# A vision block on one core: the last steps' v tokens ahead of their gates, and the first convolution blocks between the last turns of the gates

## The chip, the cores and the metric

One core of one Trainium2 chip runs the kernel. The metric is the device time in microseconds (us) of one execution, the median over several. All data are float32. The engines are PE (TensorE, matmuls and the turning of tiles by an identity matrix), DVE (VectorE), ACT (ScalarE), POOL (GpSimd) and SP (SyncE, which here only issues DMAs). Each engine runs its own list of instructions in order; semaphores order them against each other.

## The reference, cut to what matters

```python
h = patches(x) @ proj_w.T + proj_b            # 64 images, 36 patches each, D = 192
h = concat([cls, h]) + pos_embedding          # 37 positions per image
u = layernorm(h)
z = conv3(u @ W_lin.T + b_lin)                # 576 channels: two gates' inputs, then v; causal, 3 taps
xs, v = z[:, :384], z[:, 384:] + u
for i in range(2):                            # ORDERS
    v = v + softmax_over_channels(xs[i]) * causal_conv(filter[i], v)
h = h + v + v @ W_out.T + b_out
h = h + tree_ffn(layernorm(h))                # 21 nodes, 11 levels, gelu coefficients
```

## The kernel before, in words

The 64 x 36 patch rows are cut into 19 tiles of 126 rows (a 127th row carries position 0). Tiles go in steps of four: step 0 has tiles 0 to 3, step 4, the last (`LAST`), only 16 to 18. Two tiles are a pair and hold seven images.

**First half, token rows on partitions.** Per step: PE embeds a tile (L1066), DVE adds positions and takes moments (L785, L787), POOL makes `rstd` (L580, L583), DVE normalises into `u` (L797). PE turns `u` by pairs (`turn`, L1079, L1083) and ACT copies it into `uTA` and `uTB` (L646, L647). Then five channel chunks follow, one "event" each: PE projects (`in_project`, L1100), ACT applies the last tap (`last_tap`, L662), DVE the first two (`first_taps`, L811, L814), POOL corrects the first positions (L610). Chunks 0 to 2 hold the inputs of the two gates, chunks 3 and 4 hold v and the node scores. An event of steps 0 to 3 is 504 columns wide, of the last step 288.

**Back to tokens.** When a step's chunks are there, PE turns each tile back: `turn_gates` (three matmuls, L1115) and `turn_v` (L1125, L1127). For the gates DVE takes maxima (L819), ACT exponentials with sums (L681), DVE reciprocals (L831), and POOL multiplies (L599), or DVE itself for the last three tiles (L895). For v, DVE copies the scores (L825) and adds `u` (`v_tokens`, L771). Both land in `stage`, which has four slots, tile t in slot t mod 4. A slot is free for tile t when the DMA that wrote its last pair to memory has landed (`slot_free`, semaphore `written`). Tiles 12 to 15 and 18 use a spare buffer in `xbuf`.

**Through memory.** SP writes rows to DRAM (L390) and reads them back with images along the free axis into `VG` (L402). Pairs 0 to 4 (tiles 0 to 9) go as whole rows, `token_rows`; from tile 10 on, v and gates go apart, `v_rows` and `gate_rows`. SP's list is one queue of waits and DMAs, written out by hand, and the gates of tiles 12 to 15 go by POOL's queue.

**Second half.** After a warm-up matmul (L1050) the convolution runs: per order eight blocks of 16 matmuls (L1201) of v with a Toeplitz matrix, each followed on DVE by a multiplication with the gate and an addition (`gating`). The first six blocks are gated for the first 42 images while the last ones are still being fetched (`EARLY`, semaphores `part_gated`, `g_mid`), and for the rest when `g_in` and `pool_in` say that they are there. Block n needs block n - 8's bank, and a block of the second order the sums of the first. Two more warm-up matmuls, then PE turns v (L1222), ACT and DVE copy it (L721, L959), and projection, node tree and feed-forward part follow to the end.

The order of the first half is set by the loops over `(g, c)`, step and chunk, that each engine runs with the same index: `back` says which tiles' gates belong to a place, `V_AT` moves v of tile 12 on, `order` lets the last step begin with chunks 3 and 4, `ahead` lets PE project one event ahead from step 3 on.

## Time and profile before

| | us |
|---|---|
| median of 3 runs (186.69 to 188.89) | 187.22 |
| the profiled execution | 187.22 |
| its span, first to last instruction | 184.8 |
| PE busy in it | 167.0 (90%) |
| DVE busy in it | 127.9 (69%) |
| ACT, POOL busy in it | 77.8, 54.7 |

The span is measured between instructions; 2.4 us of the execution's time lie around it. A share of 90% for PE is a mean over stages: it is busy nearly throughout up to 80 us, has gaps from 80 to 113 us, and is busy again behind that.

### The profile page before, as it was taken

Reading aid. Unit: us, or ns where it says so; the run is one execution under the profiler, and the core shown is the slowest. Engines: PE = TensorE matmul, PEld = TensorE weight load, DVE = VectorE, ACT = ScalarE, POOL = GpSimd, SP = SyncE. Lnnn points to the kernel's source line nnn. Section 1 sums busy time; section 2 is a strip of 40 time slices with the busy share of each in tenths; the row PEclk is TensorE's granted clock in tenths of the full one; section 3 lists DMA queues with packets and bytes.
Section 4 is the critical chain, followed back from the end, with each engine's and each line's share of the span. In section 5 each row is a group of like instructions: output and inputs, shape, how many; then the busy total and the mean of one; then the engine's idle time right before and its main releaser. Section 6 shows DMA issues by size and latency. Waiting matters only on the chain.

```text
span 184.8 us, 2956 instructions
## 1 busy us (share of the span) xinstructions
PE 167.0 (90%) x932; PEld 135.4 (73%) x932; DVE 127.9 (69%) x378; ACT 77.8 (42%) x212; POOL 54.7 (30%) x101
## 2 busy tenths in 40 slices
PE   6699969999999999999976769999999989969992
PEld 2599846775777767754545656999999778959991
DVE  4274725665688859867998955887997657867641
ACT  2100021237975596467592653000000078897431
POOL 7602020004103354336567492400000004335200
PEclk9999999999999999999999966999999999999999
DMA  6999768987771248424856978592000000000544
GB/s 198 344 386 404 279 142 184 174 163 198 208 240 45 65 153 245 127 36 149 228 135 206 219 219 253 165 181 52 0 5 0 0 0 2 4 0 0 119 140 150
DMA packets 19622, 26.88 MB, mean 145 GB/s; under 512 B 5370, under 2 KB 14562, under 8 KB 19275
## 3 DMA queue, kind: packets, MB, share of 16 engines
q1 hardware_dynamic: 18808, 24.59, 47.5%
q0 software_dynamic: 656, 1.73, 3.6%
q10 hardware_dynamic: 144, 0.39, 0.8%
q8 instruction: 7, 0.11, 0.3%
q14 instruction: 7, 0.06, 0.1%
HBM read 19.39 MB, written 7.31 MB: 145 GB/s over the span
## 4 chain that ended last, share of the span: by engine, by line
PE 72%; ACT 9%; DVE 7%; issue 4%; DMA 3%; POOL 2%; SPq 1%; DVEq 0%; ACTq 0%; POOLq 0%
PE bank L1201 18%; PE bank L1066 17%; PE bank L1100 16%; ACT zc L721 4%; DMA xbuf<-in_xT 3%; PE bank L1261 3%; PE bank L1115 3%; PE bank L1235 3%; PE bank L1236 2%; PE bank L1260 2%; PE bank L1050 2%; DVE zc L811 2%; DVE nmax L819 1%; ACT stage L681 1%; DVE zc L814 1%
## 5 line engine op out<-in xcount | busy, mean ns | idle before, releaser
L1201 PEld LDWEIGHTS bank<-VG,toep_sb 111*111 111x111 f32 x256 | 31.6, 181 | 2.3 <-issue 1.4
L1201 PE MATMUL bank<-VG,toep_sb 111*111 111x128 f32 (+1 forms) x256 | 32.6, 292 | 0.0
L721 ACT COPY zc<-bank 64x144 f32<-64x144 f32 (+1 forms) x51 | 13.3, 262 | 35.9 <-PE bank L1222 34.8
L1100 PE MATMUL bank<-uTA,wlinA_sb 128*128 128x504 f32 (+5 forms) x50 | 23.7, 556 | 1.0 <-ACT uTB L647 0.7
L662 ACT ACTIVATE zc<-bank,convw_sb 128x504 f32<-128x504 f32 (+5 forms) x25 | 18.2, 734 | 14.5 <-PE bank L1100 14.5
L1100 PE MATMUL bank<-uTB,wlinB_sb 128*128 128x504 f32 (+5 forms) x50 | 23.4, 549 | 0.0
L811 DVE SCALAR_TENSOR_TENSOR zc<-bank,convw_sb,zc 128x490 f32<-128x490 f32 (+3 forms) x25 | 16.9, 678 | 8.2 <-ACT zc L662 8.2
L1066 PE MATMUL bank<-wproj_sb,VG 128*127 128x192 f32 x120 | 21.0, 327 | 0.5 <-DVE h L771 0.4
L1066 PEld LDWEIGHTS bank<-wproj_sb,VG 128*127 128x127 f32 x120 | 19.6, 189 | 2.3 <-issue 2.3
L1066 PE MATMUL bank<-wproj_sb,xbuf 128*127 128x192 f32 x108 | 19.6, 331 | 1.6 <-DMA wproj_sb<-in_wproj 0.8
L1066 PEld LDWEIGHTS bank<-wproj_sb,xbuf 128*127 128x127 f32 x108 | 17.7, 191 | 3.8 <-issue 1.5
L599 POOL TENSOR_SCALAR stage<-stage,rsum 127x192 f32<-127x192 f32 x24 | 18.1, 768 | 6.7 <-DVE rsum L831 6.7
L814 DVE SCALAR_TENSOR_TENSOR zc<-bank,convw_sb,zc 128x476 f32<-128x476 f32 (+3 forms) x25 | 16.8, 670 | 0.9
L681 ACT ACTIVATE stage<-bank,nmax 127x192 f32<-127x192 f32 x28 | 11.5, 418 | 13.1 <-DVE nmax L819 13.0
L1100 PEld LDWEIGHTS bank<-uTB,wlinB_sb 128*128 128x128 f32 (+1 forms) x50 | 9.1, 182 | 10.2 <-issue 9.6
L631 POOL TENSOR_SCALAR vareps<-mv 127x2 f32<-127x2 f32 (+1 forms) x10 | 2.4, 240 | 44.3 <-DVE mv L974 37.8
L771 DVE TENSOR_TENSOR zc<-bank,VG 111x512 f32<-111x512 f32 (+4 forms) x23 | 12.1, 524 | 4.1 <-PE bank L1201 3.9
L1115 PE MATMUL bank<-ident_sb,zc 128*127 128x128 f32 x57 | 10.4, 305 | 3.8 <-ACT stage L681 2.1
L771 DVE TENSOR_TENSOR h<-bank,h 127x384 f32<-127x384 f32 (+1 forms) x14 | 7.3, 527 | 9.4 <-PE bank L1236 6.3
L1115 PEld LDWEIGHTS bank<-ident_sb,zc 128*127 128x127 f32 x57 | 8.9, 211 | 6.3 <-issue 4.0
L610 POOL TENSOR_TENSOR zc<-zc,kz 128x28 f32<-128x28 f32 (+3 forms) x25 | 5.6, 233 | 26.3 <-DVE zc L811 26.3
L1235 PE MATMUL bank<-woutA_sb,zc 128*127 128x214 f32 x38 | 10.5, 358 | 2.9 <-ACT zc L721 1.6
(112 smaller groups left out, 276.7 us busy)
## 6 DMA issues: line engine op xcount, KB each, us to landing
VG<-in_xT SPq DMA_DIRECT2D x10, 381.0 KB, 8.3
xbuf<-in_xT SPq DMA_DIRECT2D x8, 381.0 KB, 16.3
token_rows<-stage SPq DMA_DIRECT2D x5, 567.0 KB
VG<-token_rows SPq DMA_DIRECT2D x15, 189.0 KB
toep_sb<-filter_rows SPq DMA_DIRECT2D x3, 660.8 KB
out_rows<-h SPq DMA_DIRECT2D x9, 189.0 KB
toep_sb<-filter_rows SPq DMA_DIRECT2D x3, 327.8 KB
strip_sb<-filter_rows SPq DMA_DIRECT2D x3, 327.8 KB
```

Of the source, the lines that this page charges most:

```text
L599: ins = nc.gpsimd.tensor_scalar(s, s, rsum[:, t, i:i + 1], None, ALU.mult)
L662: nc.scalar.activation(zc[0:m, g % 2, ch, cols], z_bank(n)[0:m, cols], ACT.Identity, bias=convw_sb[0:m, ch, 3:4], scale=convw_sb[0:m, ch, ...
L681: nc.scalar.activation(gates(t)[:, :, i, :], xs_bank(t)[0:ROWS, i * D:(i + 1) * D].rearrange("p (g d) -> p g d", g=GROUPS), ACT.Exp, bias= ...
L721: nc.scalar.copy(to, src[:, :, 1:]).then_inc(vT_copied, 1)
L771: return nc.vector.tensor_tensor(o, a, b, op)
L811: nc.vector.scalar_tensor_tensor(dst[:, :, 1:], src[:, :, 0:PATCHES - 1], convw_sb[0:m, ch, 1:2], dst[:, :, 1:], ALU.mult, ALU.add).then_i ...
L814: nc.vector.scalar_tensor_tensor(dst[:, :, 2:], src[:, :, 0:PATCHES - 2], convw_sb[0:m, ch, 0:1], dst[:, :, 2:], ALU.mult, ALU.add).then_i ...
L1066: ins = mm(tok_bank(t)[0:ROWS, 0:D], images(t)[:, c * ROWS:(c + 1) * ROWS], wproj_sb[:, c, :], start=(c == 0), stop=(c == KCH - 1))
L1100: ins = mm(z_bank(n)[0:m, cols], w[0:rows, c0:c0 + m], src[0:rows, g % 2, cols], start=a, stop=not a)
L1115: ins = nc.tensor.transpose(xs_bank(t)[0:ROWS, c * 128:(c + 1) * 128], zc[:, g % 2, c, rows_of(t)], ident_sb[:, :])
L1201: ins = mm(y_block(n)[:, :, j:j + wide], toep[i][:, d, :], V3[:, :, d:d + wide], start=True, stop=True)
L1235: mm(dst, vTA[s % 2][:, cols], woutA_sb[:, :], start=True, stop=False)
```

## The change

**Order of events.** `EVENTS` lists 25 events: steps 0 to 2 as before, then chunks 3 and 4 of step 3, chunks 3 and 4 of step 4, then chunks 0 to 2 of step 3 and chunks 0 to 2 of step 4. Both odd turns of `u` and the normalising of tiles 16 to 18 move up to the first of these places, and POOL's `rstd` of step 4 further up.

**Order of tiles.** v of tiles 8 to 15 comes two tiles per event, that of tiles 16 to 18 at the event behind; gates come as dictionaries (`GATES_AT`, `EXPS_AT`, `SUMS_AT`).

**SP's list.** v of tiles 10 and 11 is written, waited for and read at once; then v of 12 to 15, the rows of the fifth pair (tiles 8 and 9), v of 16 to 18, and their reads; all gates behind. The gates of tiles 12 to 15 leave POOL's queue for SP's.

**PE.** The gates of tiles 15 to 18 are turned from the first matmul of the convolution on, with halves of its first two blocks between them. The warm-up matmul ahead of the convolution is gone, one of the two behind it too. The banks of the blocks are renumbered.

**Buffers.** Slots of tiles 16 and 17 move to `wproj_sb`. Clearing `vTB` moves from DVE to POOL.

```diff
+        EVENTS = ([(g, c) for g in range(LAST - 1) for c in range(len(ZCH))]
+                  + [(g, c) for g in (LAST - 1, LAST) for c in (3, 4)] + [(g, c) for g in (LAST - 1, LAST) for c in range(3)])
+
+        GATES_AT = {(g + 1, c): [STEPS[g][k] for k in ks] for g in range(LAST - 1) for c, ks in ((1, [0]), (2, [1]), (3, [2, 3]))}
+        GATES_AT.update({(LAST, 2): [12], (LAST, 3): [13], (LAST, 4): [14]})
+        GATES_AT.update({(LAST + 1, c): [15 + c] for c in range(4)})
+        V_AT = {at_: ts for at_, ts in GATES_AT.items() if at_[0] < LAST - 1}
+        V_AT.update({(LAST - 1, c): [8 + 2 * c, 9 + 2 * c] for c in range(4)})
+        V_AT[LAST - 1, 4] = STEPS[LAST]
...
+        def normalised_at(g, c):
+            if (g, c) == (LAST - 2, 4):
+                return STEPS[LAST]
+            return at(g + 1, 2 * c - 2) + at(g + 1, 2 * c - 1) if c and g < LAST - 1 else []
...
         def slot_free(queue, t):
-            if t // BATCH == LAST - 1 or t == TILES - 1:
+            if t >= SPARE:
 
                 queue.wait_ge(tok_ready, TILES)
             elif t >= BATCH:
-                p = (t - BATCH * (1 if t < 3 * BATCH else 2)) // 2
+                p = (t - BATCH) // 2
                 queue.wait_ge(written[p], 16)
...
-        Y_BANKS = [0, 1, 4, 5, 7, 2, 3, 6]
+        Y_BANKS = [1, 2, 5, 4, 0, 7, 3, 6]
...
+            image = [t // 2 * PAIR_IMAGES for t in (SPLIT, SPARE, SPARE + 2, DVE_SCALES)] + [IMAGES]
+            sp.wait_ge(vtok_ready, SPARE)
+            to_memory(sp, v_rows, SPLIT, 2, 0, v_written[0])
+            sp.wait_ge(v_written[0], 16)
+            from_memory(sp, v_rows, image[0], PAIR_IMAGES, 0, v_in)
+            sp.wait_ge(vtok_ready, DVE_SCALES)
+            to_memory(sp, v_rows, SPARE, BATCH, 0, v_written[1])
+            write_pair(sp, SPLIT // 2 - 1)
+            sp.wait_ge(vtok_ready, TILES)
+            to_memory(sp, v_rows, DVE_SCALES, 2, 0, v_written[2])
+            to_memory(sp, v_rows, TILES - 1, 1, 0, v_written[2])
+            sp.wait_ge(v_written[1], 16)
+            from_memory(sp, v_rows, image[1], 2 * PAIR_IMAGES, 0, v_in)
             read_pair(sp, SPLIT // 2 - 1)
...
+            sp.wait_ge(v_written[2], 16 * 2)
+            from_memory(sp, v_rows, image[3], IMAGES - image[3], 0, v_in)
+            sp.wait_ge(gate_ready, SPARE)
+            to_memory(sp, gate_rows, SPLIT, 2, D, g_written[0])
...
+            RSQRT_AT = {(1, 4): 3, (LAST - 2, 3): LAST}
...
+            for k in range(2):
+                nc.gpsimd.memset(vTB[k][64:128, :], 0.0).then_inc(vTB_ready, 1)
...
-            warm_up(WARM_MOVE, rewarm)
-            pe.wait_ge(pairs_in, PAIRS_IN)
-            pe.wait_ge(v_in, 16 * GROUPS * 3)
+            node_sums()
+
+            BETWEEN = {(0, 0): [15], (0, 4): [16], (1, 0): [17], (1, 4): [18]}
...
                     for j in range(BLK):
+                        for t in BETWEEN.get((n, j), []):
+                            turn_gates(t)
+                        if n == 0 and j == 0:
+                            pe.wait_ge(vtok_ready, TILES)
+                            pe.wait_ge(pairs_in, PAIRS_IN)
+                            pe.wait_ge(v_in, 16 * GROUPS * V_READS)
...
-            warm_up(2, rewarm, into=Y_BANKS[0])
+            warm_up(1, rewarm, into=Y_BANKS[0])
```

Three places show how the instructions move. PE, where the convolution begins, before (three matmuls of `ident_sb` and `zc` are one tile's gates, those of `woutT_sb` the node sums, `toep_sb` the convolution):

```order
L1115 MATMUL bank<-ident_sb,zc 127x128 x6
L1136 MATMUL bank<-wlinA_sb,woutT_sb 128x22
L1137 MATMUL bank<-wlinB_sb,woutT_sb 128x22
L1136 MATMUL bank<-wlinA_sb,woutT_sb 65x22
L1137 MATMUL bank<-wlinB_sb,woutT_sb 65x22
L1115 MATMUL bank<-ident_sb,zc 127x128 x9
L1050 MATMUL bank<-wproj_sb 128x512
L1201 MATMUL bank<-VG,toep_sb 111x64x2 x7
```

and now:

```order
L1173 MATMUL bank<-wlinB_sb,woutT_sb 65x22
L1151 MATMUL bank<-ident_sb,zc 127x128 x3
L1241 MATMUL bank<-VG,toep_sb 111x64x2 x4
L1151 MATMUL bank<-ident_sb,zc 127x128 x3
L1241 MATMUL bank<-VG,toep_sb 111x64x2 x3
L1241 MATMUL bank<-VG,toep_sb 111x64
L1151 MATMUL bank<-ident_sb,zc 127x128 x3
L1241 MATMUL bank<-VG,toep_sb 111x64x2 x4
L1151 MATMUL bank<-ident_sb,zc 127x128 x3
```

Nine turning matmuls (tiles 16 to 18) and a warm-up stood in one row ahead of the first convolution matmul; now three (tile 15) do, and the nine stand inside the first two blocks.

DVE at the start of step 3, before, with what each row waits for (`zc` rows are the two taps of an event, `u` the normalising, `scores` and `stage` one tile's v):

```order
L814 SCALAR_TENSOR_TENSOR zc<-bank,convw_sb,zc 64x14x34 [waits tap1_ready]
L831 RECIPROCAL rsum<-esum 127x2 [waits exp_ready] x2
L811 SCALAR_TENSOR_TENSOR zc<-bank,convw_sb,zc 128x14x35 [waits tap2_ready]
L814 SCALAR_TENSOR_TENSOR zc<-bank,convw_sb,zc 128x14x34 [waits tap1_ready]
L811 SCALAR_TENSOR_TENSOR zc<-bank,convw_sb,zc 128x14x35 [waits tap2_ready]
L814 SCALAR_TENSOR_TENSOR zc<-bank,convw_sb,zc 128x14x34 [waits tap1_ready]
L797 TENSOR_SCALAR u<-h,mv,rstd 127x192 [waits rstd_ready,vtok_ready] x2
L819 TENSOR_REDUCE nmax<-bank 127x2 [waits xs_ready]
L825 COPY scores<-bank 127x21 [waits written2,v_ready]
L771 TENSOR_TENSOR stage<-bank,u 127x3x64
```

and now, from the row behind that first one:

```order
L837 TENSOR_SCALAR u<-h,mv,rstd 127x192 [waits rstd_ready,vtok_ready] x3
L872 RECIPROCAL rsum<-esum 127x2 [waits exp_ready] x2
L852 SCALAR_TENSOR_TENSOR zc<-bank,convw_sb,zc 128x14x35 [waits tap2_ready]
L855 SCALAR_TENSOR_TENSOR zc<-bank,convw_sb,zc 128x14x34 [waits tap1_ready]
L866 COPY scores<-bank 127x21 [waits written2,v_ready]
L811 TENSOR_TENSOR stage<-bank,u 127x3x64
...
L852 SCALAR_TENSOR_TENSOR zc<-bank,convw_sb,zc 64x14x35 [waits tap2_ready]
L855 SCALAR_TENSOR_TENSOR zc<-bank,convw_sb,zc 64x14x34 [waits tap1_ready]
L860 TENSOR_REDUCE nmax<-bank 127x2 [waits xs_ready]
L866 COPY scores<-bank 127x21 [waits written3,v_ready]
L811 TENSOR_TENSOR stage<-bank,u 127x192
```

Three normalisings now stand ahead of the two reciprocals (tiles 6 and 7), and v of tile 10, the first row that waits for `written3`, comes after two events of step 3 in place of four.

SP, from the read of the fourth pair on, before:

```order
L402 DMA VG<-token_rows 36x7x192 x3
L390 DMA token_rows<-stage 126x2x576
L390 DMA v_rows<-stage 126x2x192
L402 DMA VG<-token_rows 36x7x192 x3
L390 DMA v_rows<-xbuf 126x4x192
L402 DMA VG<-v_rows 36x7x64 x3
L390 DMA v_rows<-stage 126x2x192
L390 DMA v_rows<-xbuf 36x192
L390 DMA gate_rows<-stage 126x2x384
L402 DMA VG<-v_rows 36x14x64 x3
L402 DMA VG<-v_rows 36x8x64 x3
L402 DMA VG<-gate_rows 36x7x128 x3
```

and now:

```order
L424 DMA VG<-token_rows 36x7x192 x3
L412 DMA v_rows<-stage 126x2x192
L424 DMA VG<-v_rows 36x7x64 x3
L412 DMA v_rows<-xbuf 126x4x192
L412 DMA token_rows<-stage 126x2x576
L412 DMA v_rows<-wproj_sb 126x2x192
L412 DMA v_rows<-xbuf 36x192
L424 DMA VG<-v_rows 36x14x64 x3
L424 DMA VG<-token_rows 36x7x192 x3
L424 DMA VG<-v_rows 36x8x64 x3
L412 DMA gate_rows<-stage 126x2x384
L424 DMA VG<-gate_rows 36x7x128 x3
```

The write of a pair of gates no longer stands ahead of the last six v reads, and the three reads of the fifth pair's rows now stand between them.

## Rows read from the trace of the kernel before

**Rows 1.** Chain that ended last, pieces of 87 to 148 us: start, us, what
```profile
87.30 0.33 PE bank L1115 x3
...
111.70 1.71 PE bank L1050 x2
113.41 32.48 PE bank L1201 x256
145.88 1.72 PE bank L1050 x4
```

**Rows 2.** Windows: each engine's busy us (instructions), granted clock, DMA share, GB/s
```profile
104.00:107.65 3.65, 2.33 (x17) 1.81 (x15) 3.43 (x10) 3.24 (x15) 3.17 (x6) 1.00 0.91 275
107.65:111.06 3.41, 1.99 (x7) 1.73 (x8) 1.53 (x6) 1.38 (x7) 3.04 (x5) 0.50 0.74 176
111.06:114.47 3.41, 3.41 (x11) 2.02 (x11) 2.04 (x7) 1.23 (x6) 1.08 (x2) 0.50 0.79 226
114.47:118.00 3.53, 3.53 (x30) 3.42 (x30) 2.49 (x8) 0.59 (x4) 0.48 (x1) 1.00 0.69 245
```

**Rows 3.** Timeline of SP, 88 to 120 us: start, us, line, DMA, count
```profile
89.00 0.31 SPq L390 DMA_DIRECT2D token_rows<-stage  x1
92.91 1.19 SPq L402 DMA_DIRECT2D VG<-token_rows  x3
...
101.03 0.32 SPq L390 DMA_DIRECT2D v_rows<-xbuf  x1
...
103.65 0.47 SPq L390 DMA_DIRECT2D v_rows<-stage  x1
104.16 0.66 SPq L390 DMA_DIRECT2D v_rows<-xbuf  x1
104.86 0.83 SPq L390 DMA_DIRECT2D gate_rows<-stage  x1
106.36 4.19 SPq L402 DMA_DIRECT2D VG<-v_rows  x6
...
116.28 0.41 SPq L390 DMA_DIRECT2D gate_rows<-xbuf  x1
119.31 0.75 SPq L402 DMA_DIRECT2D VG<-gate_rows  x2
```

**Rows 4.** Timeline of DVE, pieces of 85 to 128 us
```profile
85.15 0.21 DVE L831 RECIPROCAL rsum<-esum 127x2 f32<-127x2 f32 x2
...
88.41 0.68 DVE L797 TENSOR_SCALAR u<-h,mv,rstd 127x192 f32<-127x192 f32 x2
89.01 0.54 DVE L819 TENSOR_REDUCE nmax<-bank 127x2 f32<-127x384 f32 x1
89.47 0.17 DVE L825 COPY scores<-bank 127x21 f32<-127x21 f32 x1
...
89.82 0.71 DVE L811 SCALAR_TENSOR_TENSOR zc<-bank,convw_sb,zc 128x490 f32<-128x490 f32 x1
...
97.11 0.48 DVE L811 SCALAR_TENSOR_TENSOR zc<-bank,convw_sb,zc 128x280 f32<-128x280 f32 x1
...
102.61 0.55 DVE L819 TENSOR_REDUCE nmax<-bank 127x2 f32<-127x384 f32 x1
...
127.27 0.34 DVE L771 TENSOR_TENSOR zc<-bank,VG 111x176 f32<-111x176 f32 x1 [0.20 <-DMA VG<-gate_rows]
```

**Rows 5.** Timeline of POOL and of ACT, 84 to 91 us
```profile
85.96 3.01 POOL L599 TENSOR_SCALAR stage<-stage,rsum 127x192 f32<-127x192 f32 x4
...
90.02 0.37 ACT L646 COPY uTA<-bank 128x253 f32<-128x253 f32 x1 [1.91 <-PE bank L1083]
```

**Rows 6.** Timeline of DVE, 146 to 149 us
```profile
146.34 0.39 DVE L771 TENSOR_TENSOR toep_sb<-VG,zc 111x224 f32<-111x224 f32 x1
...
147.14 0.46 DVE L771 TENSOR_TENSOR toep_sb<-VG,zc 111x288 f32<-111x288 f32 x1
148.02 0.99 DVE L959 COPY zc<-bank 64x144 f32<-64x144 f32 x3 [0.43 <-PE bank L1222]
```

More of the change, by code:

```diff
@@ L301, in pairs_of, with event @@
             return list(range(STEPS[g][0] // 2, STEPS[g][-1] // 2 + 1))
-        def order(g, k):
-            return (k + 3) % len(ZCH) if g == LAST else k
+        def event(g, c):
+            return EVENTS[len(ZCH) * g + c]
+        GATES_IN = [max(n for n, (s, ch) in enumerate(EVENTS) if s == g and ch <= 2) + 1 for g in range(LAST + 1)]
+        V_IN = [max(n for n, (s, ch) in enumerate(EVENTS) if s == g and ch >= 3) + 1 for g in range(LAST + 1)]
         def projected(ch):
@@ L520, in _ @@
                 sp.dma_start(dst, src).then_inc(w_late, 16)
-            for p in range(SPLIT // 2):
+            for p in range(SPLIT // 2 - 1):
                 write_pair(sp, p)
@@ L604, in position_0 @@
                 n = len(ZCH) * g + c
-                ch, (cols, imgs) = order(g, c), columns(g)
+                s, ch = event(g, c)
+                cols, imgs = columns(s)
                 m = ZCH[ch][1]
@@ L655, in last_tap @@
                 n = len(ZCH) * g + c
-                ch, (cols, _) = order(g, c), columns(g)
+                s, ch = event(g, c)
+                cols, _ = columns(s)
                 m = projected(ch)
                 act.wait_ge(z_ready, n + 1)
-                if g >= 2 and c == 0:
-                    act.wait_ge(v_ready, STEPS[g - 1][0])
-                nc.scalar.activation(zc[0:m, g % 2, ch, cols], z_bank(n)[0:m, cols], ACT.Identity,
+                if s >= 2 and ch in (0, 3):
+                    act.wait_ge(xs_ready if ch == 0 else v_ready, STEPS[s - 1][0])
+                nc.scalar.activation(zc[0:m, s % 2, ch, cols], z_bank(n)[0:m, cols], ACT.Identity,
                                      bias=convw_sb[0:m, ch, 3:4], scale=convw_sb[0:m, ch, 2:3]).then_inc(tap2_ready, 1)
@@ L698, in _ @@
                         last_tap(g, c)
-                    for p in turned_in(g + 1, c):
+                    for p in turned_at(g, c):
                         u_evac(p)
@@ L702, in _ @@
                         blocks(n)
-                    for t in back(g - 1, c - 1 if len(STEPS) - 2 <= g < len(STEPS) else c):
+                    for t in EXPS_AT.get((g, c), []):
                         exponentials(t)
@@ L801, in first_taps @@
                 n = len(ZCH) * g + c
-                ch, (cols, imgs) = order(g, c), columns(g)
+                s, ch = event(g, c)
+                cols, imgs = columns(s)
                 m = ZCH[ch][1]
-                dst = zc[0:m, g % 2, ch, 1:cols.stop].rearrange("p (b l) -> p b l", l=PATCHES)
+                dst = zc[0:m, s % 2, ch, 1:cols.stop].rearrange("p (b l) -> p b l", l=PATCHES)
                 src = z_bank(n)[0:m, 1:cols.stop].rearrange("p (b l) -> p b l", l=PATCHES)
@@ L911, in _ @@
             tt(woutB_sb[0:64, 128:D], woutB_sb[0:64, 128:D], ident_sb[0:64, 0:64], ALU.add).then_inc(wout_ready, 1)
-            for k in range(2):
-                nc.vector.memset(vTB[k][64:128, :], 0.0).then_inc(wout_ready, 1)
-            dve.wait_ge(wout_ready, 4)
-            for k in range(2):
-                nc.vector.memset(vTB[k][64:65, :], 1.0).then_inc(wout_ready, 1)
             nc.vector.reciprocal(spread[:, :], rstd[:, :]).then_inc(spread_ready, 1)
@@ L1088, in in_project @@
                 n = len(ZCH) * g + c
-                (c0, _), (cols, _) = ZCH[order(g, c)], columns(g)
-                m = projected(order(g, c))
+                s, ch = event(g, c)
+                (c0, _), (cols, _) = ZCH[ch], columns(s)
+                m = projected(ch)
                 if n == len(ZCH) - 1:
                     pe.wait_ge(w_centred, 4)
-                pe.wait_ge(uT_copied, 2 * (pairs_of(g)[-1] + 1))
+                pe.wait_ge(uT_copied, 2 * (pairs_of(s)[-1] + 1))
                 if n == THREE:
@@ L1099, in in_project @@
                 for w, src, rows, a in ((wlinA_sb, uTA, 128, True), (wlinB_sb, uTB, 128, False)):
-                    ins = mm(z_bank(n)[0:m, cols], w[0:rows, c0:c0 + m], src[0:rows, g % 2, cols], start=a, stop=not a)
+                    ins = mm(z_bank(n)[0:m, cols], w[0:rows, c0:c0 + m], src[0:rows, s % 2, cols], start=a, stop=not a)
                 ins.then_inc(z_ready, 1)
@@ L1158, in _ @@
                 turn(p, u_ready, uT_ready, uT_copied)
-            for g in range(len(STEPS) + 1):
+            for g in range(len(STEPS)):
                 for c in range(len(ZCH)):
```

157 lines of the change are left out of this document (79 added, 78 removed).

## The prediction

> **What bounds the kernel now.** I read the chain that ended last first, then windows over its gap, then the timelines of SP and DVE. The profiled execution took 187.22 us, the median of the runs, with a span of 184.8 and 2.4 around it, so the sum can be made against it as it stands.
>
> The chain shows that the convolution is one piece of PE, 113.41 to 145.88, and that two matmuls of warm-up take 1.71 right ahead of it and four take 1.72 behind it [rows 1]. What ends earlier or later is therefore the start of that piece, as long as DVE and the gates keep up. Two things allow the start. One is PE's own row: the turn of the last gates, then the warm-up, which ended at 113.41. The other is data: SP issued the last six v reads from 106.36 to 110.55 [rows 3]; they landed between 110.55 and the first convolution matmul. So the new order must move both, and the data are the harder part. The v of the last tile was ready when DVE began a maximum at 102.61 [rows 4]; SP came to its write at 103.65, was done with it at 104.82, issued a write of gates to 105.69, waited, and needed 4.19 for six reads [rows 3].
>
> The granted clock fell to 0.50, the lower level (1.2 GHz), at 107.65, after a stretch of 3.65 us in which PE was busy 2.33, and was back at the upper (2.4 GHz) at 114.47, after 3.41 us of unbroken work [rows 2]. So the convolution ran its first 1.06 us at half speed and lost 0.53.
>
> **The last v token.** Two events of 504 columns no longer stand ahead of it on DVE. What is late next is a buffer. Tile 10 goes into the slot of tile 6, and its v row waits until the pair of tiles 6 and 7 is in memory. That needs their gates, which POOL scales in 3.01 us [rows 5]. Their reciprocals began at 85.15 [rows 4]; now three normalisings stand ahead (two took 0.60 to the next row, so 0.9 [rows 4]), and POOL, freed of the earlier `rstd`, starts at 86.2 and ends at 89.2 (before 88.97). The write of such a pair was issued at 89.00 and its read released at 92.91, 3.9 later [rows 3]. Tile 10 cannot be stored before 93.1.
>
> DVE gets there sooner. From 85.15: normalising 0.9, reciprocals 0.16, one event of 504 columns (two rows of 0.71 [rows 4], 1.4) make 87.6. v of tiles 8 and 9 then waits for PE, which turns `u` of both pairs first. ACT took the turned pair at 90.02 [rows 5], 0.9 behind the end of the normalising at 89.09 [rows 4]; so with both pairs one behind the other v starts at 88.4, and ACT's tap of the next event, behind the same copies, ends at 89.1. That event ends at 90.5, a maximum (0.46 to the next row) at 91.0. DVE waits there 2.1 us, and all behind it.
>
> Behind 93.1 DVE has nine v tokens at 0.35 (89.47 to 89.82), two events of 288 columns at 0.97 (a row is 0.48), one of 504 at 1.4, three maxima at 0.46 and four reciprocals at 0.08 [rows 4]: 3.15 + 1.94 + 1.4 + 1.38 + 0.32 = 8.2, and some 0.3 of waits for the turns of tiles 17 and 18. The last v token is there at 101.6, **1.0 earlier**. The bounds: 3.6 to 4.3 for the write give 101.3 to 102.0; without the slot's wait it would be 99.5.
>
> **From there to the convolution.** SP writes for 1.17 as before, to 102.8. Then it waits for the write of tiles 12 to 15. It came to that late, since it waits right behind the write of tiles 10 and 11 and reads them first: about 100.6. A write took 3.03 from issue to release (116.28 to 119.31) when little was ahead, 5.33 (101.03 to 106.36) with a read of token rows ahead [rows 3]; so 103.6 to 105.9, and I take 104.0. Nine reads follow, six for 4.19 and three of token rows for 1.19 [rows 3]: 109.4. The last lands 0 to 2.7 behind its issue (110.55 to 113.22 is all that the trace allows); I take 1.8: **the convolution starts at 111.2**, 2.2 earlier; bounds 109.6 to 114.0. PE is ready: tile 15's gates follow tile 13's exponentials, at about 109.3.
>
> By the Trainium skill (DMA: Bandwidth & Descriptors, Rules for kernel authors) a DMA is issued early and its semaphore waited for late, behind other work, since the fixed part of a DMA then overlaps; the new list does the opposite at tiles 10 and 11. That page's figure for the fixed part (its section Anatomy of one DMA), about 2.0 us, in place of the 3.4 that I use for tiles 12 to 15, would as an estimate start the convolution at 109.8; the releases of 3.03 and 3.91 measured here [rows 3] speak against that.
>
> **Inside the convolution.** Three turns of gates stand in it, 0.33 each [rows 1]: +1.0. Their exponentials are a chain of ACT, DVE and PE, but a half block of about 1 us lies between two turns, and one link (maximum 0.54, exponentials 0.9) is only a little longer: 0 to 1.0, I take 0. PE does little from 106.8 to 111.2 (turns and node sums, about 1.5 us of work), less than in the stretch ahead of the fall before. I assume the clock low at the start and back at about the same time, 114.5: 3.3 us at half speed lose 1.6 in place of 0.53, **+1.1**. If it never falls, -0.5; if it falls only at the start and lasts 6.8 as before, +2.9.
>
> **Gates.** The last scaling ends about 117.2, 1.3 later than before, but DVE no longer clears `vTB`, so the first gating stays near 119. SP's four rounds of writes and reads run from 109.4 to about 125, landing 126.8, before the last of 127.27 [rows 4]. PE needs the first late part only for the ninth block, at 129.8: cover 2 us, so nothing. POOL's memsets lie beside the convolution.
>
> **Behind it.** One of two warm-ups is gone: 0.86 of 1.72 [rows 1]. The v turn needs the first part of the last gating, ready at 146.73, so PE gains 0.85; but DVE's copies need all of it (147.60) and took 0.99 from 148.02 [rows 6], so they start 0.4 earlier: **-0.5**, between -0.3 and -0.9.
>
> The sum: -2.2 + 1.0 + 1.1 - 0.5 = -0.6, so **186.6 us**. About 1% is what a measurement of this kernel can tell from no change.
>
> **Rivals.** *The data come as early as the order suggests* (A). The fourth pair's write lands early, or SP's reads run on without waits, so that the convolution starts at 109.3, near its bound. Then -4.1 + 1.0 + 1.1 - 0.5 = -2.5: 184.7. For it: nothing but DMA landings is between; against it: 3.9 us for that very write [rows 3].
>
> *The DMAs are the bound* (B). In 104 to 107.65 the DMA engines were busy 0.91 [rows 2]. The token rows of the fifth pair now share the last stretch with the v reads, and the last landing stays at 113.4: 0 + 1.0 - 0.5 = +0.5, the clock costing what it cost before: 187.7. Here the change does not do what it says.
>
> *The clock makes it slower* (C). PE stands from about 91.7 to 93.9 behind the v turn of tile 12, which waits for tile 10's slot. If the clock falls there, projections and turns to 97.4 run at half speed and the last v comes 1.0 later, the convolution at 112.2 (-1.2). Without a warm-up ahead it then begins at half speed and stays so for 6.8 us, as long as the low stretch lasted before [rows 2]: 3.4 lost in place of 0.53, +2.9. With 1.0 and -0.5: +2.2, 189.4. It decides when both low stretches come. The low stretch measured before argues for it; that PE was busy until 91.7 against the first.
> The Trainium skill (TensorE: Matmul & The Clock Gate, HAM oscillation) describes this: matmuls behind a wait for a DMA start throttled each time, and cost half of the throttled time. The trace agrees with the half: warm-up matmuls took 1.71 for two there, 1.72 for four at full clock [rows 1].
>
> **How the numbers follow.** Forecast 0.45, A 0.20, B 0.23, C 0.12. 1% of 187.22 is 1.9, so faster means below 185.3: A's 0.20 but for 0.03, and 0.05 of the forecast, whose start may be as early as 109.6: 0.22. Slower means above 189.1: C's 0.12 but for 0.02, and 0.01 of the forecast, 0.11. Within 1%: 0.67. The range leaves out half of A, below, and most of C, above, some 0.2 in all: 184.6 to 188.8.
>
> **What would show it.** Right: a DVE wait of about 2 us at the first `v` row of tile 10, released by the DMA of `token_rows`; the last v row at 101.6; SP's last v read issued near 109.4; the first convolution matmul at 111.2; PEclk 0.5 in it up to 114.5; the gap between convolution and v turn 0.9 shorter. Wrong: no such wait and a convolution at 109; a granted clock of 1.0 at its start; waits of PE for `gated` or `v_added` inside it, which would mean that the gates come too late.

## The result, and the profile after

| | before | after |
|---|---|---|
| median, runs beside each other | 187.34 us (4 runs, 186.69 to 188.89) | 190.83 us (4 runs, 190.22 to 192.0) |
| ratio, 95% interval | | 1.018 [1.010, 1.026] |
| the profiled execution, its span | 187.22, 184.8 | 192.0, 189.6 |
| convolution's first matmul to its end | 113.41 to 145.88 | 113.64 to 151.28 |

The change made the kernel slower by about 3.5 us. The prediction had 186.6, a range of 184.6 to 188.8, and 0.11 for slower. The profiled execution is 4.8 above that of before, 1.3 more than the medians show; the trace is read for where the time went, not for the last tenth. Some executions of every kernel here take a few per cent longer than the rest; medians are over all runs, ratios over the fast ones alone.

Line numbers moved: the convolution, L1201, is L1241 now, the turn of gates L1115 is L1151, SP's write L390 is L412, its read L402 L424, DVE's L771 L811. The chain that ended last, from the fourth pair's write on (start, us, what):

```profile
89.33 4.03 DMA token_rows<-stage
...
109.29 5.31 DMA gate_rows<-stage
...
115.85 4.46 DMA gate_rows<-xbuf
...
121.57 4.15 DMA gate_rows<-xbuf
...
128.55 4.19 DMA VG<-gate_rows
132.77 0.35 DVE zc L811
...
133.75 17.53 PE bank L1241 x128
```

In [rows 1] the chain went through PE's turns and its 256 matmuls in one piece. Now it goes through SP's reads and writes of gates: three waits for a write to land, a last landing, and only then the second half of the convolution. SP's timeline:

```profile
94.62 0.41 SPq L412 DMA_DIRECT2D v_rows<-stage  x1
99.57 1.19 SPq L424 DMA_DIRECT2D VG<-v_rows  x3
...
104.53 1.66 SPq L424 DMA_DIRECT2D VG<-v_rows  x3
106.30 1.58 SPq L424 DMA_DIRECT2D VG<-token_rows  x3
107.97 1.27 SPq L424 DMA_DIRECT2D VG<-v_rows  x3
109.29 1.01 SPq L412 DMA_DIRECT2D gate_rows<-stage  x1
114.61 1.19 SPq L424 DMA_DIRECT2D VG<-gate_rows  x3
115.85 0.41 SPq L412 DMA_DIRECT2D gate_rows<-xbuf  x1
120.33 1.19 SPq L424 DMA_DIRECT2D VG<-gate_rows  x3
121.57 0.41 SPq L412 DMA_DIRECT2D gate_rows<-xbuf  x1
...
125.73 3.24 SPq L424 DMA_DIRECT2D VG<-gate_rows  x6
```

In [rows 3] the gates of tiles 10 and 11 were written at 104.86, ahead of the v reads. Now they are written at 109.29, and the next write waits for this one's landing and read, the third for the second's; the writes of the last three tiles (122.02 and 122.50) follow the third without a wait. PE's timeline (start, busy, line; in brackets the idle time before and its releaser; its first two rows are the same two matmuls at the lower and at the upper clock):

```profile
95.03 1.96 PE L1136 MATMUL bank<-uTA,wlinA_sb 128*128 128x504 f32 x2
...
99.11 1.04 PE L1136 MATMUL bank<-uTA,wlinA_sb 128*128 128x504 f32 x2
...
113.64 1.32 PE L1241 MATMUL bank<-VG,toep_sb 111*111 111x128 f32 x8 [2.37 <-DMA VG<-v_rows]
114.78 0.82 PE L1151 MATMUL bank<-ident_sb,zc 128*127 128x128 f32 x3
115.39 1.78 PE L1241 MATMUL bank<-VG,toep_sb 111*111 111x128 f32 x8
116.98 0.94 PE L1151 MATMUL bank<-ident_sb,zc 128*127 128x128 f32 x3
117.71 1.44 PE L1241 MATMUL bank<-VG,toep_sb 111*111 111x128 f32 x8
118.97 0.51 PE L1151 MATMUL bank<-ident_sb,zc 128*127 128x128 f32 x3
119.32 12.98 PE L1241 MATMUL bank<-VG,toep_sb 111*111 111x128 f32 x104
133.75 17.52 PE L1241 MATMUL bank<-VG,toep_sb 111*111 111x128 f32 x128 [1.45 <-DVE zc L811]
```

The convolution still starts when v has landed, now 4.4 us behind the last v read's issue (109.24). It stops for 1.45 ahead of the ninth block. DVE's timeline shows the wait for tile 10's slot, the last v row, the last scaling and the first late gating:

```profile
93.46 0.18 DVE L866 COPY scores<-bank 127x21 f32<-127x21 f32 x1 [2.66 <-DMA token_rows<-stage]
...
102.85 0.35 DVE L811 TENSOR_TENSOR xbuf<-bank,u 127x192 f32<-127x192 f32 x1
...
121.26 0.60 DVE L943 TENSOR_SCALAR xbuf<-xbuf,rsum 127x192 f32<-127x192 f32 x2
...
132.77 0.34 DVE L811 TENSOR_TENSOR zc<-bank,VG 111x176 f32<-111x176 f32 x1 [3.36 <-DMA VG<-gate_rows]
```

The first late gating, at 127.27 in [rows 4], is at 132.77. The windows (columns as in [rows 2]) show the clock (last but two), three times at 0.50:

```profile
94.17:97.59 3.42, 3.42 (x7) 1.84 (x8) 3.35 (x12) 0.91 (x4) 1.90 (x4) 0.50 0.75 184
...
111.06:114.65 3.59, 1.23 (x10) 1.03 (x10) 0.88 (x4) 1.72 (x8) 3.42 (x6) 1.00 0.71 190
114.65:118.07 3.42, 3.42 (x18) 3.42 (x17) 0.74 (x3) 0.91 (x4) 1.50 (x2) 0.50 0.55 145
...
135.13:138.55 3.42, 3.42 (x19) 3.42 (x18) 3.31 (x8) 0.00 (x0) 0.00 (x0) 0.50 0.00 0
```

Each of three waits of PE (2.54 for tile 10's slot, 2.37 for v, 1.45 for the gates) is followed by a stretch at the lower clock (1.2 GHz), which begins 0.1, 1.0 and 1.4 us behind the first matmul after the wait. Two of them, 6.84 us, lie in the convolution; before, 1.06 us of it did. The sum: 0.23 for the start, 1.0 for the three turns (three of 0.33 as in [rows 1]), 2.9 for the clock (3.42 lost in place of 0.53), 1.45 for the gap make 5.6, against 5.4 measured at its end. The clock's part is that of this execution: e13_tail2 below, the same kernel up to that end, had one low stretch of 6.83 from 111.27 on, 5.4 of it in the convolution, and the third from 135.16.

### The profile page after: what moved, and what is told of

Read it like the earlier page. It is cut to its first block, busy times and chain, and to the rows that moved or that the text cites. A ratio compares the mean times of both kernels' runs of the same rounds, so it can differ in the third digit from the quotient of the medians.

```text
span 189.6 us, 2959 instructions
## 1 busy us (share of the span) xinstructions
PE 168.0 (89%) x928; PEld 137.1 (72%) x928; DVE 125.8 (66%) x374; ACT 78.2 (41%) x212; POOL 53.5 (28%) x101
## 4 chain that ended last, share of the span: by engine, by line
PE 57%; DMA 15%; DVE 7%; ACT 7%; SPq 6%; issue 4%; POOL 2%; DVEq 0%; ACTq 0%; POOLq 0%
PE bank L1101 17%; PE bank L1136 14%; PE bank L1241 9%; SPq L424 5%; DMA gate_rows<-xbuf 5%; DMA xbuf<-in_xT 3%; ACT zc L761 3%; PE bank L1302 3%; DMA gate_rows<-stage 3%; PE bank L1276 3%; DMA VG<-gate_rows 2%; DMA token_rows<-stage 2%; PE bank L1277 2%; PE bank L1301 2%; PE bank L1151 1%
## 5 line engine op out<-in xcount | busy, mean ns | idle before, releaser
L1241 PE MATMUL bank<-VG,toep_sb 111*111 111x128 f32 (+1 forms) x256 | 35.0, 302 | 3.8 <-DMA VG<-v_rows 2.4
L1241 PEld LDWEIGHTS bank<-VG,toep_sb 111*111 111x111 f32 x256 | 33.5, 191 | 4.8 <-issue 4.1
L1136 PE MATMUL bank<-uTA,wlinA_sb 128*128 128x504 f32 (+5 forms) x50 | 24.7, 576 | 0.8 <-ACT uTB L688 0.7
L1136 PE MATMUL bank<-uTB,wlinB_sb 128*128 128x504 f32 (+5 forms) x50 | 23.8, 557 | 0.0
L811 DVE TENSOR_TENSOR zc<-bank,VG 111x512 f32<-111x512 f32 (+4 forms) x23 | 12.0, 523 | 6.1 <-DMA VG<-gate_rows 3.4
L723 ACT ACTIVATE stage<-bank,nmax 127x192 f32<-127x192 f32 x24 | 9.8, 417 | 14.0 <-DVE nmax L860 14.0
L860 DVE TENSOR_REDUCE nmax<-bank 127x2 f32<-127x384 f32 x19 | 10.1, 547 | 6.4 <-PE bank L1151 6.3
L811 DVE TENSOR_TENSOR h<-bank,h 127x384 f32<-127x384 f32 (+1 forms) x14 | 7.3, 527 | 9.4 <-PE bank L1277 6.3
L1151 PEld LDWEIGHTS bank<-ident_sb,zc 128*127 128x127 f32 x57 | 8.8, 204 | 3.7 <-DVE zc L855 2.1
## 6 DMA issues: line engine op xcount, KB each, us to landing
xbuf<-in_xT SPq DMA_DIRECT2D x8, 381.0 KB, 16.5
```

The source lines that it names most:

```text
L811: return nc.vector.tensor_tensor(o, a, b, op)
L860: nc.vector.tensor_reduce(nmax[:, t, :], xs_bank(t)[0:ROWS, 0:2 * D].rearrange("p (a d) -> p a d", a=2), AX_X, ALU.max, negate=True).then_ ...
L1136: ins = mm(z_bank(n)[0:m, cols], w[0:rows, c0:c0 + m], src[0:rows, s % 2, cols], start=a, stop=not a)
L1151: ins = nc.tensor.transpose(xs_bank(t)[0:ROWS, c * 128:(c + 1) * 128], zc[:, g % 2, c, rows_of(t)], ident_sb[:, :])
L1241: ins = mm(y_block(n)[:, :, j:j + wide], toep[i][:, d, :], V3[:, :, d:d + wide], start=True, stop=True)
```

## The experiments

Each is the changed kernel with the edit shown. "The anchor" is SP's issue of the fourth pair's rows (89.33 in the changed kernel, 89.00 before); no edit touches what stands ahead of it, so it tells how late an execution already was. Each profile is one execution. A table at the end of the section counts from the anchor.

**Turns ahead of the convolution.** The first suspicion was the turns inside it.

```diff
-            BETWEEN = {(0, 0): [15], (0, 4): [16], (1, 0): [17], (1, 4): [18]}
+            BETWEEN = {(0, 0): [15, 16, 17, 18]}
```

> Gates of tiles 16 to 18 are turned right behind tile 15's, ahead of the wait for the data, instead of between halves of the first two blocks; all else as in the changed kernel. Theory 'the gates come late because their turns stand behind the data wait': the last scaling, at 121.9 us in the changed kernel, ends near 118, the last gate rows land near 129 instead of 132.8, PE's gap of 1.45 us inside the convolution goes, and with it the low clock behind it (1.7 us): 187.5 to 189. Rival 'SP's rounds of writes and reads make the gates late, whenever they are scaled': the rows land within 1 us of 132.8 and the time stays at 190 to 191.

Measured: 191.31 us (4 runs), ratio to before 1.014 [1.005, 1.024]. In its profile (an execution of 192.53) the last scaling ended at 118.4 in place of 121.9, and yet the first late gating came at 133.42, since SP's rounds stood where they had stood:

```profile
115.45 1.19 SPq L424 DMA_DIRECT2D VG<-gate_rows  x3
116.69 0.41 SPq L412 DMA_DIRECT2D gate_rows<-xbuf  x1
120.90 1.20 SPq L424 DMA_DIRECT2D VG<-gate_rows  x3
...
126.41 3.48 SPq L424 DMA_DIRECT2D VG<-gate_rows  x6
```

Gates that are ready 3.5 earlier gain nothing that these runs can tell. The rival was right, in the landing; the median lies 0.3 above its range.

**A warm-up while PE waits for v.**

```diff
                         if n == 0 and j == 0:
+                            warm_up(2, wlinA_sb[:, 0:512])
                             pe.wait_ge(vtok_ready, TILES)
```

> Two matmuls of 512 columns on constant weights go ahead of the wait for the data, behind tile 15's turn. Theory 'the missing warm-up costs the clock': no stretch at 0.50 over 114.65 to 118.07, first two blocks 1.7 us shorter, gates 1 us earlier, so 188 to 189.3. Rival 'the clock falls anyway, as in the kernel before, where it stood at 0.50 in spite of a warm-up': the stretch stays or only moves, 190 to 191.

Measured: 192.92 (4 runs), 1.027 [1.019, 1.035]. The low clock at the start was gone, and the first two blocks were done at 117.7, 1.6 earlier. The gates were not, and PE waited:

```profile
117.76 12.98 PE L1242 MATMUL bank<-VG,toep_sb 111*111 111x128 f32 x104
134.18 18.19 PE L1242 MATMUL bank<-VG,toep_sb 111*111 111x128 f32 x128 [3.44 <-DVE zc L811]
```

A gain of 1.6 ahead of a later wait became 2.0 more of that wait, and the low stretch around it was longer, 6.83 from 132.37 on: the second 128 matmuls took 18.19 in place of 17.52. So the rows of the gates bound the changed kernel, not the clock at its start. The theory was right on the clock, wrong on the time.

**Other slots for tiles 10, 11, 16 and 17**, so that no v row waits for the fourth pair.

```diff
+            if t in (SPLIT, SPLIT + 1):
+                return spare_w[:, t - SPLIT:t - SPLIT + n]
+            if t in (DVE_SCALES, DVE_SCALES + 1):
+                return stage[0:ROWS, t % BATCH + 2:t % BATCH + 2 + n]
```

> v and gates of tiles 10 and 11 go into the slots in wproj_sb, those of 16 and 17 into the slots of stage that tiles 6 and 7 had; so tile 10's v need not wait for the write of the fourth pair. Theory 'that wait of 2.7 us carries through': no DVE wait at 90.7, no low clock at 94.2 to 97.6, last v row 2.5 to 3.5 us earlier (99.8 to 100.6), and the convolution 1.5 to 3 us earlier (110.6 to 112), time 187 to 189.5. Rival 'the DMA engines set the start': v rows earlier, but the convolution still at 113 or later, time 190 to 191.

Measured: 191.67 (4 runs), 1.018 [1.010, 1.026]. DVE's wait of 2.66 and the low clock behind it were gone and the last v row came at 99.24, 3.6 earlier. The convolution came no earlier, at 114.96. (The rest of the edit changes which write the new slots wait for.)

```profile
99.51 1.19 SPq L430 DMA_DIRECT2D VG<-v_rows  x3
...
104.26 2.03 SPq L430 DMA_DIRECT2D VG<-v_rows  x3
...
108.83 1.27 SPq L430 DMA_DIRECT2D VG<-v_rows  x3
```

SP waits until 99.5 for the write of tiles 10 and 11 with the other writes queued behind. PE, with its own work done early, waited 7.29, and the clock was low from 110.08 to 120.32, 5.4 us of that in the convolution. The term that the prediction took most care over, the last v token, does not set the start alone: the rival was right in the start, its range ended 0.7 below the median.

**Without the reads of the fifth pair's rows** (so 7 images of v and gates are missing from `VG`, and the output is wrong; PE and DVE wait for three reads fewer; one execution).

```diff
-            read_pair(sp, SPLIT // 2 - 1)
...
+            sp.wait_ge(written[4], 16)
             sp.wait_ge(gate_ready, SPARE)
```

> Leaves out the three reads of the fifth pair's token rows (tiles 8 and 9), so these images are convolved with what lies in VG from before; their write stays and is waited for ahead of the gates. Theory 'the DMA engines are the bound of the last stretch, and the fifth pair's rows stand in it': the convolution starts 2.5 to 3.5 us earlier than the 113.64 us of the changed kernel. Rival 'the landing is 4.4 us of latency behind the last issue, whatever lies ahead': it starts 1.6 us earlier, as the issue does. The time itself moves little by either, since the gate rows still come by the same rounds (near 131).

Measured: 189.54 in one execution. The last v read's issue ended at 108.53, 0.7 earlier, the convolution started at 111.37, 2.3 earlier. The DMA share from 111.06 to 114.65 was 0.33 in place of 0.71:

```profile
111.06:114.65 3.59, 3.57 (x30) 3.37 (x29) 1.95 (x7) 2.63 (x12) 3.59 (x7) 1.00 0.33 104
```

So three reads of the fifth pair cost the start 2.3 us, 2.5 from the anchor: 0.7 to 1.0 in SP's queue and 1.6 between the last issue and the landing, in the DMA engines, which the v reads share with them. That is more than the 1.6 of the rival and at the lower end of the theory. The start of 21.8 behind the anchor lies 2.0 below the earliest of the kernels with the same list and those reads. The gates' gap grew to 3.12 at the same time.

**The next write ahead of the wait for the one before.**

```diff
             to_memory(sp, gate_rows, SPLIT, 2, D, g_written[0])
-            sp.wait_ge(g_written[0], 16)
-            from_memory(sp, gate_rows, image[0], PAIR_IMAGES, 1, g_mid)
             sp.wait_ge(gate_ready, SPARE + 2)
             to_memory(sp, gate_rows, SPARE, 2, D, g_written[1])
+            sp.wait_ge(g_written[0], 16)
+            from_memory(sp, gate_rows, image[0], PAIR_IMAGES, 1, g_mid)
...
```

> SP's list of gates: a write of the next pair goes ahead of the wait for the write before it, so that a write's landing is waited for behind other work; nothing else. Theory 'four rounds of write, wait and read on one queue make the gates late': the last gate rows land at 131 to 132 in place of 132.8 to 133.4, since the last three tiles, scaled only at 121.9, now set it; PE's gap of 1.45 us shrinks to under 0.7, time 1 to 2.5 us below the changed kernel's 190.8. Rival 'contention of the DMA engines makes each landing 4 us': no change in the landing, 190 to 192.

> e6 and the gates' turns of tiles 16 to 18 ahead of the wait for the data, as in e1. Theory 'rounds and interleaving each hide the other': with both gone the last gates are written by 120 and land at 128 to 129.5, PE has no gap in the convolution and no low clock behind the gap, convolution from 115.4 to about 149.5, time 187.5 to 189. Rival (rounds alone matter, or neither): as e6, 189 to 191.

(The second has the edit of e1_turns_ahead as well.) Measured: 190.12 (4 runs), 1.014 [1.010, 1.019], and 188.30 (10 runs), 1.004 [1.000, 1.009]. With both, the convolution ran without a gap:

```profile
114.61 33.03 PE L1241 MATMUL bank<-VG,toep_sb 111*111 111x128 f32 x256
```

The first late gating came at 131.39 and 130.35, 1.0 and 1.9 earlier than in the changed kernel from the anchor. The first run alone can't be told from the changed kernel by its ratio, and its median missed the theory's range by 0.3; the second run's time was as its theory had it, its landing 0.9 later. Turns ahead were worth nothing that can be told while the rounds stood, and 1.8 us with them taken apart: of two causes one behind the other, the one that is covered shows nothing when it is undone alone. Part of the 1.8 is the turns' own time in the convolution, and part the clock, low in it for 4.5 us in the first profile (up to 118.56) and for 2.6 in the second (up to 117.22).

The Trainium skill (DMA: Bandwidth & Descriptors, Rules for kernel authors) wants a DMA issued early and its semaphore waited for late; the prediction held that rule against tiles 10 and 11 only. The runs bear it out where it was not applied: the same DMAs in the other order brought the late gates in 1.0 us earlier from the anchor (1.4 by the profiles' own times), and PE's gap of 1.45 went.

**All of it:** rounds, turns, slots, v of 10 and 11 read behind the write of 12 to 15, with and without the warm-up of e2_warm.

> e7 with the slots of e3, two warm-up matmuls as in e2, and the read of v of tiles 10 and 11 behind the write of tiles 12 to 15. Theory 'SP's wait right behind the write of tiles 10 and 11 is what kept e3's early v tokens from the memory': tiles 12 to 15 are written at 97 to 98.5 in place of 100.7, the last v read is issued at 106 to 107.5 in place of 110.1, the convolution starts at 110.5 to 112.5 with the clock high, and the time is 184.5 to 187.5. Rival 'the DMA engines are full in this stretch': the convolution at 113.5 or later, 187.5 to 189.5.

> As e8_all but without the warm-up matmuls ahead of the convolution, so that it starts when the v data are there. Theory (in e8_all the warm-up, at half clock, held the start at 114.2, and the data were in by about 110.5 to 111.5, three to four us behind the last issue at 107.4): the convolution starts at 110.5 to 111.7, loses 1.7 to 3.4 of it to a low clock, ends 1 to 2 earlier than in e8_all: 185.5 to 187. Rival (the data themselves landed at about 114, as in the other variants): start 113.5 or later at a low clock, 188 to 189.

Measured: 187.66 (10 runs), 1.000 [0.996, 1.005], and 187.84 (10 runs), 1.000 [0.994, 1.005]. With the warm-up the convolution started at 114.22, as its rival had it. Without:

```profile
107.66 2.93 SPq L430 DMA_DIRECT2D VG<-v_rows  x3
...
113.82 34.11 PE L1247 MATMUL bank<-VG,toep_sb 111*111 111x128 f32 x256 [0.94 <-DMA VG<-v_rows]
```

From the anchor the start is 23.5 behind, against 25.0 with the warm-up, and the low clock takes more than the 1.5 back (34.11 for the convolution in place of 31.98). That is nearer the rival than the theory, in the start and in the median: the data were not in at 111.7. SP's last v reads needed 2.93 to issue, in e8_all, with the same list, 1.27; the share of the DMA engines from 110 to 114 was 0.90. The first late gating came at 129.04 and no longer waited for a DMA.

**The gates of tiles 12 to 15 on POOL's queue again**, in place of two of SP's rounds: alone; with turns ahead; and with turns ahead, slots and v as in e10_no_warm, without and with one group of warm-up matmuls.

```diff
             pool.wait_ge(gate_ready, DVE_SCALES)
+            to_memory(pool, gate_rows, SPARE, BATCH, D, g_written[1])
...
+            pool.wait_ge(g_written[1], 16)
+            from_memory(pool, gate_rows, SPARE // 2 * PAIR_IMAGES, 2 * PAIR_IMAGES, 1, pool_in)
```

> Undoes one part of the change: the gates of tiles 12 to 15 go by POOL's queue again, as one write and one read, so SP has two rounds for gates in place of four (tiles 10 and 11, then 16 to 18). Theory (the number of rounds one behind the other on one queue sets the gates): the last gates land 4 to 8 us earlier than 132.8 in the changed kernel, at 125 to 129; PE has no gap behind the eighth block (1.45 us, and with it the third low stretch of the clock), so about 3 us less: 187 to 188.5. Rival (the DMA engines' traffic or the scaling sets them, as POOL's DMA does not move the bytes faster): the last landing stays at 131 or later, time 190 to 191.

> The changed kernel with the gates handled as before in both respects: tiles 15 to 18 turned ahead of the convolution, and the gates of tiles 12 to 15 written and read by POOL's queue. The new order of events, of v and of the fifth pair's rows stays. Theory (the loss of the change is the gates' rows, which come late through turns inside the convolution and four rounds on one queue; only both undone together help, since e9b_pool_gates alone had to wait for tile 15's gates): last gates land at 126.5 to 129, no gap of PE in the convolution, low clock once, about 3 us less than the changed kernel, 187.5 to 189. Rival (the new order of v costs by itself, through its DMA traffic and the turns' place): convolution from 115.5 or later and 189.5 to 191.

> As e10_no_warm (187.84; its v data were there for a start at 113.82, its last gates at 118.9 to 128), but with the gates of tiles 12 to 15 on POOL's queue in place of the rounds taken apart on SP. If the queue alone matters: the last gates land at 126 to 128, no PE gap in the convolution, time within 0.5 us of e10_no_warm. If the bytes matter: last landing as in e10_no_warm or later.

> As e12b_pool_all (187.86), with one group of warm-up matmuls (two in the trace) between the last turn and the wait for the data. Theory: it fits beside the wait (2 us at half clock) and gives back part of the 3.4 us that the convolution loses at a low clock start: 186.5 to 187.5, the best of the kernels. Rival: at half clock it ends behind the landing of the data, as the two groups of e8_all did, and nothing is gained: 187.5 to 188.5.

Measured: 197.69 (4 runs), 1.052 [1.042, 1.061]; 193.98 (6 runs), 1.034 [1.028, 1.041]; 187.86 (10 runs), 0.996 [0.991, 1.001]; 188.17 (12 runs), 1.002 [0.998, 1.007]. The third is within 0.5 of e10_no_warm, as expected, the fourth where its rival had it: the warm-up gave nothing back. The first two were not expected by either theory. In the first, one write for four tiles waits for tile 15, whose turn stands behind v, and POOL's list has another wait, for the last turns, ahead of it; so it is issued at 121.99, and the first late gating comes at 137.64:

```profile
121.99 0.94 POOL L413 DMA_DIRECT2D gate_rows<-xbuf  x1 [1.45 <-PE bank L1148]
```

That second wait came with where I put the write, so this run prices the queue badly. The second (e15_gates_before) has no such fault and tells more:

```profile
110.95 1.50 POOL L623 TENSOR_SCALAR xbuf<-xbuf,rsum 127x192 f32<-127x192 f32 x2 [0.95 <-DVE rsum L868]
...
112.62 4.46 POOL L623 TENSOR_SCALAR xbuf<-xbuf,rsum 127x192 f32<-127x192 f32 x6
117.77 0.94 POOL L413 DMA_DIRECT2D gate_rows<-xbuf  x1 [0.70 <-POOL xbuf L623]
```

With v first, POOL begins to scale tile 12 at 110.95, in the kernel before at 104.47:

```profile
104.47 1.50 POOL L599 TENSOR_SCALAR xbuf<-xbuf,rsum 127x192 f32<-127x192 f32 x2 [0.61 <-DVE rsum L831]
...
111.50 0.94 POOL L390 DMA_DIRECT2D gate_rows<-xbuf  x1 [0.30 <-POOL xbuf L599]
```

Counted from the anchor (91.58 there) that is 3.9 us later than before, and the first late gating 42.8 behind it, against 38.3 before and 43.4 in the changed kernel. So handling the gates as before does not bring them back, and the theory of that run falls. But v ahead of gates costs little of the 3.9. With the other slots, so that no v row waits for the fourth pair, v stands first too, and the same scaling begins 16.5 behind the anchor in e3_slots, e8_all, e10_no_warm and e14_pool_warm1, 1.0 later than before:

```profile
107.46 1.51 POOL L629 TENSOR_SCALAR xbuf<-xbuf,rsum 127x192 f32<-127x192 f32 x2 [0.95 <-DVE rsum L874]
```

(In the profile of e12b_pool_all, with the same slots, it is 17.6.) In the changed kernel and the variants that keep its slots it is 19.4 to 20.8. So the wait for tile 10's slot, which does not set the start of the convolution by itself, is what delays these gates; e3_slots gains nothing by it since its rounds on SP stand.

The span of e15_gates_before is 1.8 above the changed kernel's, and it was 2.25 late at the anchor already, since its PE ran 3.41 us from 10.28 on at the low clock. That is not all: two of its executions, 193.13 both, had a mean granted clock of 0.972 and 0.971, as the changed kernel's (0.970 to 0.981). Why its median is the second highest stays open.

**The tail.**

```diff
-            warm_up(1, rewarm, into=Y_BANKS[0])
+            warm_up(2, rewarm, into=Y_BANKS[0])
```

> The changed kernel with two warm-up matmuls (four in the trace) behind the convolution, as before. Theory (the term of -0.5 in the prediction): in the profile the stretch from the convolution's end to the first v turn grows by 0.3 to 0.9 us against the changed kernel (151.28 to 154.15 and on); the medians differ by less than their uncertainty, 190.5 to 192. Rival (one warm-up fewer lets the clock fall behind the convolution and costs more than it saves): the same or less time with two, 189 to 190.5.

Measured: 191.59 (4 runs), 1.023 [1.012, 1.034], where the changed kernel had 1.018 [1.010, 1.026] in other runs, which is no difference that can be told. In the profile, from the convolution's end to the first projection: 151.04 to 154.32, 3.28, as before (145.88 to 149.16), in place of 2.87. The term is 0.41, as the theory had it.

**Side by side**, from the profiles, in us:

| kernel | start of the convolution behind the anchor | first late gating behind it | gap of PE ahead of the ninth block | end of the convolution behind the anchor | ratio to before |
|---|---|---|---|---|---|
| before | 24.4 | 38.3 | none | 56.9 | 1 |
| changed | 24.3 | 43.4 | 1.45 | 61.9 | 1.018 |
| e1_turns_ahead | 26.1 | 44.0 | 1.57 | 62.5 | 1.014 |
| e2_warm | 24.0 | 43.6 | 3.44 | 62.8 | 1.027 |
| e3_slots | 25.3 | 44.7 | 0.93 | 61.8 | 1.018 |
| e4b_no_fifth_pair | 21.8 | 41.1 | 3.12 | 59.6 | |
| e6_rounds | 25.2 | 42.5 | none | 60.1 | 1.014 |
| e7_rounds_turns | 25.8 | 41.5 | none | 58.8 | 1.004 |
| e8_all | 25.0 | 38.7 | none | 57.0 | 1.000 |
| e10_no_warm | 23.5 | 38.7 | none | 57.6 | 1.000 |
| e13_tail2 | 23.8 | 43.7 | 1.35 | 62.2 | 1.023 |
| e14_pool_warm1 | 24.1 | 39.8 | none | 56.9 | 1.002 |
| e15_gates_before | 25.2 | 42.8 | 1.41 | 61.3 | 1.034 |
| e9b_pool_gates | 25.1 | 46.7 | 4.12 | 65.3 | 1.052 |

The start does not order the ratios: it is 24.0 in e2_warm, with 1.027, and 25.0 in e8_all, with 1.000. The second column does roughly: up to 41.5 the ratio is at most 1.004, from 42.5 on at least 1.014. Within the two groups it does not; the clock in the convolution adds its part, as in e6_rounds, which has no gap. e15_gates_before stands out by more. e12b_pool_all is not in the table: its profiled execution took 193.06, 5.2 above its median, and had a gap of 3.45 and the late gating 43.3 behind the anchor. So how late the gates come can differ between executions of one kernel, and a row of the table carries less than a ratio.

## Why the prediction was wrong

- **"so nothing" for the gates** is the step that failed. It had the last scaling at 117.2 (measured 121.9, e1_turns_ahead 118.4), a last landing of 126.8 (132.8), and a cover of 2 us. It let four rounds run from 109.4 to about 125; each write took 4.15 to 5.31 from issue to release, and the next was not issued meanwhile, but for those of the last three tiles. The row for that was at hand: a write took 5.33 to its release with reads ahead of it [rows 3], and the first of the four stands right behind nine reads. The 3.03 from 116.28 on, which the prediction sets against it, is that of a write of 54 KB; the 378 KB ahead of it, the size of the first three rounds, took 3.38:

```profile
115.93 0.31 SPq L390 DMA_DIRECT2D gate_rows<-stage  x1
```

  Two things were left unasked: that the write of tiles 10 and 11 moves from 104.86 to 109.29, and that those of tiles 12 to 15, one write at 111.50 before, now come at 115.85 and 121.57. The DMA engines waited too. Windows of before and, below it, of after:

```profile
113.00:121.00 8.00, 8.00 (x58) 7.56 (x58) 6.45 (x21) 0.91 (x4) 2.26 (x3) 0.91 0.72 216
```

```profile
113.00:121.00 8.00, 7.36 (x48) 7.32 (x49) 3.10 (x10) 2.71 (x12) 4.38 (x8) 0.79 0.42 125
```

  Their share fell from 0.72 to 0.42 just where the last landing was decided. The price was 1.45 of gap and 1.7 of the low clock behind it, 3.2 for a term put at nothing. e7_rounds_turns, with the rounds apart and the turns ahead, has neither and is at 1.004; e8_all and e10_no_warm, with the v order's own waits gone too, are at 1.000.
- **"the last lands 0 to 2.7 behind its issue ... I take 1.8"**: measured 4.4, outside the stated bounds. SP's last read was issued by 109.24 (forecast 109.4), in part by luck: the reads began at 104.53 in place of 104.0, behind the writes of a v row that was 1.5 late, and took 4.7 in place of 5.4. The start came 2.4 later than forecast, all of it behind that issue, and the -2.2 of the sum came out as +0.2. This is rival B, whose start of 113.4 came out as 113.64. The 2.7 was taken from a stretch without the fifth pair's rows; in e4b_no_fifth_pair, also without them, it is 2.8.
- **The clock** went in part as rival C had it: low at 94.17, in projections and turns, so that the last v row came at 103.1 in place of 101.6. In the convolution C had one low stretch of 6.8 at its start; there were two of 3.42, the first about at the forecast's price (1.2, forecast 1.1), the second behind the gates' gap, which C did not have. C's start of 112.2 did not hold. B's landing and C's clock together make 190.6 by the prediction's own prices (187.22 + 0 + 1.0 + 2.9 - 0.5), near the median of 190.83, but by luck: that leaves out the gap of 1.45, and its 2.9 stands for another stretch. Still, the prediction treated as rivals what could come together, and so its range ended at 188.8.
- **The sum** with the measured terms: 186.6, 2.4 for the start, 3.2 for the gates, 0.1 for the clock at the start and 0.1 for the tail make 192.4, where the profiled execution had 192.0.
- **The estimate of 109.8** beside the Trainium skill put 2.0 us in place of a whole write. By the Trainium skill (DMA: Bandwidth & Descriptors, Anatomy of one DMA) the time of the bytes comes on top of that, and both are fitted to DMAs that GpSimd issues; for 378 KB they make 2.9 us, as an estimate. The writes of that size that SP issued here took 3.38 and more.
- **Right:** the wait for tile 10's slot (2.66, forecast 2.1, released by the DMA named); the tail -0.41 (forecast -0.5); the three turns in size (forecast 1.0; the first 128 matmuls of the convolution took 18.66 with them and 17.28 without them in e1_turns_ahead, of which 0.2 is the clock). The waits inside the convolution, named as what would show it wrong, are there.
- The Trainium skill (TensorE: Matmul & The Clock Gate, HAM oscillation) says that matmuls behind a wait for a DMA start throttled each time. Here the trace has a low stretch behind each of three such waits, from 94.17, 114.65 and 135.13, but the last two waits were followed by 1.0 and 1.4 us at the upper clock first. e2_warm shows that work in the wait for v avoided the second of them (granted clock 1.00 from 114.65 to 118.07), and that this is worth nothing while something else is later.
- **Not settled:** whether an order exists that has v first and beats the kernel before. The best here, e12b_pool_all, has 0.996 [0.991, 1.001].

## What to carry to other kernels

When one stream is moved ahead of another through the same queue, work out the second stream's last landing as carefully as the first's: 2 us of cover behind four rounds of write, wait and read are none. Put the next write ahead of the wait for the last one. And test suspected causes together as well as alone: turns ahead were worth nothing that could be told alone, and 1.8 us once the rounds were apart.
